# A factorization kernel on one core: the 16 pairs inside the duos become one unit at the end of each tile

### What does this kernel compute?

```python
e = jnp.stack([tbl_0[ids[:, 0]], ..., tbl_31[ids[:, 31]]], axis=1)   # 512 x 32 x 64
rows, cols = np.triu_indices(32, k=1)                                 # 496 pairs of fields
p = e[:, rows, :]
q = e[:, cols, :]
pij = jnp.einsum('bpe,dpe,bpd->bp', p, kernel, q)                     # kernel 64 x 496 x 64
z = pij @ W.T + b                                                     # to 256
h = jnp.concatenate([z, dense_ctx], axis=1)
h = jnp.maximum(h @ W_top1 + b_top1, 0.0)                             # to 512
h = jnp.maximum(h @ W_top2 + b_top2, 0.0)                             # to 256
y = h @ W_top3
```

### Which lines change?

The duos' own pairs no longer ride along: each tile gets a last unit, `OWN`, of 16 pairs, made by 16 matmuls of 64 columns (all from the rows 64 to 127 of the array) and one multiply that reads every second field. The other units become n fields wide in place of n + 1, and some are cut anew: 38 units a tile in place of 39. Who sums a unit, which a loop with weights chose before, now stands in a table of letters (D VectorE, A ScalarE, P GpSimd). ScalarE had 812 pairs and 64 own pairs of all tiles and has 896; GpSimd had 28 units of 412 pairs and has 25 of 388; VectorE had 672 and has 700. Of the last tile's gathers 17 in place of 14 are issued ahead of the pooled units of tile 2. The unit numbers of the tail's parts move by one.

```diff
@@ cut_units
-            rest = left - UNIT_FIELDS
             n = min(left, UNIT_FIELDS)
-            if left == UNIT_FIELDS or rest == 2 or rest == 4:
-                n = UNIT_FIELDS - 2
-            if left == UNIT_FIELDS and m == 4:
-                n = 4
-            units.append((m, i0, n, n == left))
+            if left - n == 2 or (left == UNIT_FIELDS and m == 4) or (i0 == 0 and m == 14):
+                n = 4 if m in (4, 14) else UNIT_FIELDS - 2
+            units.append((m, i0, n))
             i0, left = i0 + n, left - n
-    return units
+    return units + [(OWN, 0, DUOS // 2)]
...
-POOL_UNITS = ((), (31, 33, 35, 37), (9, 14, 17, 21, 25, 29, 33, 35, 37), (5, 7, 9, 11, 14, 17, 20, 21, 23, 25, 27, 29, 31, 33, 35))
+SUMMED_BY = ("DADADADDADADADAADAADADADADADAADADADADD",
+             "DADADADDADADADADDADAADADADADADPAPAPADP",
+             "DADADADDADADAPADPADAAPADAPADDDPAPAPADP",
+             "DADADADPAPAPAPADPADPAPAPAPAPDDPAPAPADD")
+POOL_UNITS = tuple(tuple(u for u in range(UNITS) if by[u] == "P") for by in SUMMED_BY)
+ACT_UNITS = [{u for u in range(UNITS) if by[u] == "A"} for by in SUMMED_BY]
...
-EARLY_GATHERS, GATHERS_EACH = (32, 32, 14, 0), (0, 0, 3, 0)
+EARLY_GATHERS, GATHERS_EACH = (32, 32, 17, 0), (0, 0, 3, 0)
...
-ACT_UNITS = share_sums()
...
-LATE = 31
+LATE = 30
...
@@ TensorE
-                at, width = first_column(2 * m) + i0 * DIM, (n + extra) * DIM
...
-                for half in range(2):
-                    own = slice(half * DIM, (half + 1) * DIM)
-                    done = pe.matmul(t_ps[g % T_BUFFERS][:, half, 0:width], rows[own, m, :],
-                                     k_sb[own, at:at + width], start=True, stop=True)
-                if u == 0:
+                if m is OWN:
                     pe.wait_ge(k_first_loaded, 16)
-                    done = pe.matmul(t_ps[g % T_BUFFERS][:, 1, width:width + DIM], rows[DIM:2 * DIM, 0, :],
-                                     k_first[DIM:2 * DIM, :], start=True, stop=True)
+                    for c in range(DUOS):
+                        half, at = divmod(c * DIM, n * DIM)
+                        column = first_column(2 * c) + 2 * c * DIM
+                        kernel_of = k_first if c == 0 else k_sb[:, column:column + DIM]
+                        done = pe.matmul(t_ps[g % T_BUFFERS][:, half, at:at + DIM], rows[DIM:2 * DIM, c, :],
+                                         kernel_of[DIM:2 * DIM, :], start=True, stop=True)
+                else:
+                    at, width = first_column(2 * m) + i0 * DIM, n * DIM
+                    for half in range(2):
+                        own = slice(half * DIM, (half + 1) * DIM)
+                        done = pe.matmul(t_ps[g % T_BUFFERS][:, half, 0:width], rows[own, m, :],
+                                         k_sb[own, at:at + width], start=True, stop=True)
...
@@ VectorE
-                width = (n + extra) * DIM
-                factor = emb[tile % 2][:, i0 * DIM:i0 * DIM + width]
-                done = dve.tensor_tensor(
-                    product[g % PRODUCT_BUFFERS][:, 0:2 * width].rearrange("p (h x) -> p h x", h=2),
-                    t_ps[g % T_BUFFERS][:, :, 0:width],
-                    factor.unsqueeze(1).to_broadcast([ROWS, 2, width]), ALU.mult)
-                if u == 0:
-                    done = dve.tensor_tensor(own_pair(g), t_ps[g % T_BUFFERS][:, 1, width:width + DIM],
-                                             emb[tile % 2][:, 0:DIM], ALU.mult)
+                width = n * DIM
+                t = t_ps[g % T_BUFFERS][:, :, 0:width].rearrange("p h (i e) -> p h i e", e=DIM)
+                if m is OWN:
+                    factor = emb[tile % 2][:, :].rearrange("p (h i two e) -> p h i two e", h=2, two=2, e=DIM)[:, :, :, 0, :]
+                else:
+                    factor = emb[tile % 2][:, i0 * DIM:i0 * DIM + width].rearrange("p (i e) -> p i e", e=DIM)\
+                        .unsqueeze(1).to_broadcast([ROWS, 2, n, DIM])
+                done = dve.tensor_tensor(product_view(g), t, factor, ALU.mult)
...
@@ ScalarE
-                for half, i in ((half, i) for half in range(2) for i in range(n) if by_act(g)):
+                for half, i in ((half, i) for half in range(2) for i in range(n)):
                     terms, at = product_view(g)[:, half, i, :], COLUMNS[u] + half * n + i
                     done = act.activation(terms, terms, ACT.Copy, accum_out=act_ps[:, at:at + 1])
-                if extra:
-                    terms, at = product_view(g)[:, 1, n, :], COLUMNS[u, "own"]
-                    done = act.activation(terms, terms, ACT.Copy, accum_out=act_ps[:, at:at + 1])
-                if u == 0:
-                    at = COLUMNS["first"]
-                    done = act.activation(own_pair(g), own_pair(g), ACT.Copy, accum_out=act_ps[:, at:at + 1])
```

More of the change, by code:

```diff
@@ L39, in cut_units @@
         while left:
-            rest = left - UNIT_FIELDS
             n = min(left, UNIT_FIELDS)
-            if left == UNIT_FIELDS or rest == 2 or rest == 4:
-                n = UNIT_FIELDS - 2
-            if left == UNIT_FIELDS and m == 4:
-                n = 4
-            units.append((m, i0, n, n == left))
+            if left - n == 2 or (left == UNIT_FIELDS and m == 4) or (i0 == 0 and m == 14):
+                n = 4 if m in (4, 14) else UNIT_FIELDS - 2
+            units.append((m, i0, n))
             i0, left = i0 + n, left - n
-    return units
+    return units + [(OWN, 0, DUOS // 2)]
+OWN = None
 UNITS_OF = cut_units()
@@ L58, in first_unit @@
 def first_unit(m):
-    return next(u for u, unit in enumerate(UNITS_OF) if unit[0] == m)
-POOL_UNITS = ((), (31, 33, 35, 37), (9, 14, 17, 21, 25, 29, 33, 35, 37), (5, 7, 9, 11, 14, 17, 20, 21, 23, 25, 27, 29, 31, 33, 35))
+    return next(u for u, unit in enumerate(UNITS_OF) if unit[0] == (m or OWN))
+SUMMED_BY = ("DADADADDADADADAADADAADADADADAADADADADD",
+             "DADADADDADADADADDADAADADADADADPAPAPADP",
+             "DADADADDADADAPADPADAAPADAPADDDPAPAPADP",
+             "DADADADPAPAPAPADPADPAPAPAPAPDDPAPAPADD")
+assert all(len(by) == UNITS for by in SUMMED_BY)
+POOL_UNITS = tuple(tuple(u for u in range(UNITS) if by[u] == "P") for by in SUMMED_BY)
+ACT_UNITS = [{u for u in range(UNITS) if by[u] == "A"} for by in SUMMED_BY]
+assert all(later <= earlier for earlier, later in zip(ACT_UNITS, ACT_UNITS[1:]))
 POOL_LEVELS = (32, 16, 8)
 POOL_LAG = 5
-EARLY_GATHERS, GATHERS_EACH = (32, 32, 14, 0), (0, 0, 3, 0)
+EARLY_GATHERS, GATHERS_EACH = (32, 32, 17, 0), (0, 0, 3, 0)
 assert sum(a + b * len(c) for a, b, c in zip(EARLY_GATHERS, GATHERS_EACH, POOL_UNITS)) >= (TILES - 1) * FIELDS
-assert all(not UNITS_OF[u][3] for units in POOL_UNITS for u in units)
 def pooled(g):
     return g >= 0 and g % UNITS in POOL_UNITS[g // UNITS]
[L79 to L102, removed]
-ACT_UNITS = share_sums()
 def by_act(g):
@@ L124, in lay_columns @@
         begin = at
[L125 to L129, removed]
         for tile in reversed(range(TILES)):
@@ L146, in column_runs @@
 def column_runs():
-    runs = [(pair(1, 0), COLUMNS["first"], 1)]
-    for u, (m, i0, n, extra) in enumerate(UNITS_OF):
-        runs += [(pair(2 * m + half, i0), COLUMNS[u] + half * n, n) for half in range(2)]
-        if extra:
-            runs.append((pair(2 * m + 1, 2 * m), COLUMNS[u, "own"], 1))
+    runs = []
+    for u, (m, i0, n) in enumerate(UNITS_OF):
+        if m is OWN:
+            runs += [(pair(2 * c + 1, 2 * c), COLUMNS[u] + c, 1) for c in range(DUOS)]
+        else:
+            runs += [(pair(2 * m + half, i0), COLUMNS[u] + half * n, n) for half in range(2)]
     split = []
@@ L173 @@
 DVE_ORDER = [v for g in range(TOTAL) for v in sums_behind(g)]
-ACT_ORDER = [g for g in range(TOTAL) if by_act(g) or UNITS_OF[g % UNITS][3]]
+ACT_ORDER = [g for g in range(TOTAL) if by_act(g)]
 POOL_ORDER = [g for g in range(TOTAL) if pooled(g)]
@@ L186 @@
 AHEAD_FROM = 8
+OWN_DUO_0_WITH = 5
 ROWS_AT = {7: 2, 14: 3, 28: 0, 34: 1}
 NEXT_TILE_FROM = 28
-TAIL_PARTS = {5: (0, 0, 4), 9: (1, 0, 2), 10: (1, 2, 4), 11: (1, 4, 6), 12: (1, 6, 8), 16: (2, 0, 3), 17: (2, 3, 6),
-              18: (2, 6, 9), 19: (2, 9, 12), 23: (3, 0, 2), 24: (3, 2, 4), 25: (3, 4, 6), 26: (3, 6, 8), 31: (4, 0, 2)}
+TAIL_PARTS = {5: (0, 0, 4), 9: (1, 0, 2), 10: (1, 2, 4), 11: (1, 4, 6), 12: (1, 6, 8), 15: (2, 0, 3), 16: (2, 3, 6),
+              17: (2, 6, 9), 18: (2, 9, 12), 22: (3, 0, 2), 23: (3, 2, 4), 24: (3, 4, 6), 25: (3, 6, 8), 30: (4, 0, 2)}
 TAIL_STEPS = (BLOCKS, D1 // 128 * BLOCKS, H1 // 128 * 3, H2 // 128 * 4, H2 // 128)
@@ L205, in jobs_at @@
         for group in range(FIRST_GROUPS):
-            at = max(0, first_unit(max(1, group * per)) - (group * per >= AHEAD_FROM))
+            at = max(0, first_unit(group * per or OWN_DUO_0_WITH) - (group * per >= AHEAD_FROM))
             if at == u:
@@ L351, in product_view @@
         def product_view(g):
[L352 to L356, removed]
             n = UNITS_OF[g % UNITS][2]
-            at = 2 * (n + 1) * DIM
```

(37 more changed lines are left out.)

### What does the profiler show before the change?

How to read it: one execution, slowest core, us unless ns; L and a number is a source line. 1 busy time by engine, 2 the same in 40 slices (tenths; PEclk the granted TensorE clock), 3 DMA queues, 4 the chain that set the end, 5 groups by cost and what they waited for, 6 DMA issues and landing times.

```text
span 254.6 us, 4955 instructions
## 1 busy us (share of the span) xinstructions
PE 203.3 (80%) x952; PEld 100.3 (39%) x952; DVE 206.4 (81%) x250; ACT 205.6 (81%) x1826; POOL 185.6 (73%) x218
## 2 busy tenths in 40 slices
PE   0378867968677999997977999967775999999766
PEld 0224322333233455442343555423232546553355
DVE  0135989998999998999998978789986877899941
ACT  2016798898899999999989998997779388589951
POOL 5777777777777777777887788888893675599900
PEclk9999979788999999999979999999996899999988
DMA  4456999512111111111001100000000000000000
GB/s 103 129 170 212 311 329 341 128 43 49 43 42 26 30 26 27 27 33 26 10 3 28 27 21 15 17 18 17 20 11 3 4 0 1 0 3 1 0 3 0
DMA packets 10271, 14.61 MB, mean 57 GB/s; under 512 B 4209, under 2 KB 5601, under 8 KB 10242
## 3 DMA queue, kind: packets, MB, share of 16 engines
q1 hardware_dynamic: 6146, 10.10, 12.4%
q0 software_dynamic: 4096, 4.20, 7.0%
HBM read 14.28 MB, written 0.00 MB: 56 GB/s over the span
## 4 chain that ended last, share of the span: by engine, by line
POOL 58%; issue 16%; PE 12%; ACT 10%; DVE 2%; DMA 1%; DVEq 0%
POOL emb L397 48%; POOL product L409 11%; ACT product L628 8%; PE t_ps L499 5%; PE t_ps L541 1%; DVE product L587 1%; PE job_ps L460 1%; PE job_ps L453 1%; DMA ids_sb<-ids 1%; PE job_ps L464 1%; PE job_ps L439 1%; ACT product L631 0%; DVE pij L574 0%; PE act_ps L550 0%; PE job_ps L550 0%
## 5 line engine op out<-in xcount | busy, mean ns | idle before, releaser
L628 ACT ACTIVATE product<-product 128x64 f32<-128x64 f32 x812 | 174.6, 432 | 13.1 <-DVE product L587 13.1
L587 DVE TENSOR_TENSOR product<-t_ps,emb 128x1024 f32<-128x1024 f32 (+4 forms) x156 | 155.1, 1022 | 32.8 <-PE t_ps L499 18.6
L499 PE MATMUL t_ps<-k_sb,emb_t 64*128 64x512 f32 (+5 forms) x624 | 149.9, 585 | 24.9 <-DVE product L587 13.3
L628 ACT ACTIVATION_READ_ACCUMULATOR product<-product 128x1 f32 x812 | 167.6, 346 | 0.0
L397 POOL DMA_INDIRECT emb<-tbl,ids_sb x128 | 121.0, 945 | 38.9 <-issue 36.6
L499 PEld LDWEIGHTS t_ps<-k_sb,emb_t 64*128 64x128 f32 x624 | 57.1, 200 | 80.0 <-issue 57.8
L409 POOL TENSOR_TENSOR product<-product 128x256 f32<-128x256 f32 (+5 forms) x84 | 63.9, 767 | 17.0 <-DVE product L587 12.5
L574 DVE TENSOR_REDUCE pij<-product 128x16 f32<-128x128 f32 (+5 forms) x86 | 61.6, 723 | 6.3 <-POOL product L409 6.3
L617 ACT COPY emb_t<-job_ps 128x128 f32<-128x128 f32 (+1 forms) x28 | 14.1, 505 | 22.4 <-PE job_ps L434 22.3
L434 PE MATMUL job_ps<-ident,emb 128*128 128x128 f32 x64 | 14.9, 329 | 14.6 <-DMA emb<-tbl,ids_sb 11.2
L631 ACT ACTIVATE product<-product 128x64 f32<-128x64 f32 x60 | 26.0, 442 | 0.1
(11 more groups left out here) (42 smaller groups left out, 50.4 us busy)
## 6 DMA issues: line engine op xcount, KB each, us to landing
emb<-tbl,ids_sb POOLq DMA_INDIRECT x128, 2.4
k_sb<-k_cols SPq DMA_DIRECT2D x2, 496.0 KB, 7.8
k_sb<-k_cols SPq DMA_DIRECT2D x2, 464.0 KB, 6.3
k_sb<-k_cols SPq DMA_DIRECT2D x2, 432.0 KB, 4.0
k_sb<-k_cols SPq DMA_DIRECT2D x2, 400.0 KB, 6.4
k_sb<-k_cols SPq DMA_DIRECT2D x2, 368.0 KB, 5.4
k_sb<-k_cols SPq DMA_DIRECT2D x2, 336.0 KB, 3.4
k_sb<-k_cols SPq DMA_DIRECT2D x1, 608.0 KB, 5.5
```

Source lines behind the costliest of these rows:

```text
L499: done = pe.matmul(t_ps[g % T_BUFFERS][:, half, 0:width], rows[own, m, :], k_sb[own, at:at + width], start=True, stop=True)
L587: done = dve.tensor_tensor(product[g % PRODUCT_BUFFERS][:, 0:2 * width].rearrange("p (h x) -> p h x", h=2), t_ps[g % T_BUFFERS][:, :, 0:wi ...
L628: done = act.activation(terms, terms, ACT.Copy, accum_out=act_ps[:, at:at + 1])
```

### How long did it take before?

| what | value |
|---|---|
| median of 3 runs | 256.95 us (255.94 to 257.03) |
| profiled execution, its time | 256.46 us |
| its span in the trace | 254.6 us |
| PE busy (matmuls) | 203.3 us, 80% |
| DVE busy | 206.4 us, 81% |
| ACT busy | 205.6 us, 81% |
| POOL busy | 185.6 us, 73% |
| mean granted TensorE clock | 0.953 |

### What was predicted before the run?

VectorE was taken to set the pace where the change acts; -5.2 (its work) - 2 (GpSimd waits) + 3.6 (own unit on TensorE) + 0.4 (last multiply and reduce) gave about -3.2 us, so 253.8 us, range 249.0 to 259.0.

### Faster or slower?

Change in run time: +8.1%.

The changed kernel takes 277.0 us (276.16 to 279.68, four runs) against 256.46 us for the kernel before beside it: a ratio of 1.081, 95% interval 1.077 to 1.085. It is slower by some 20 us.

The account below looks back on a forecast made before the run.

Parts of the forecast that it names:

- mostly inside its idle time: ScalarE, whole kernel: 20 more pairs at 3.28/16 us each, 4.1 us, mostly absorbed while it would stand idle.
- some 3.5 us of TensorE: Own unit's 16 matmuls on TensorE: 7.2 us if the 32 weight loads ran one by one; overlapped, estimated at half.
- what three PSUM buffers would hide: Tile ends: the buffers hide most of the own unit's TensorE time; about 0.9 us shows at each of four, +3.6 us.
- the way to slower: Tile ends: serial weight loads, pooled last unit delaying the next tail, 2 us more each, ScalarE late: 261 us; slower 0.24.
- 5.2 forecast: VectorE's multiplies: 4.0 us from fewer column groups over 4 tiles and 1.2 us from eight fewer instructions, -5.2 us.
- the 2 us counted on: VectorE's waits for GpSimd, 6.3 us between 60 and 240 us: three fewer pooled units take back 2 us.
- 0.4 us more: End of the kernel: the last multiply and reduce are 0.4 us longer.

### Why was the prediction wrong?

The forecast was 253.8 us (249 to 259), a little faster; the kernel took 277.0 us, against 256.5 before. The gains came about as forecast, and two costs were missed or mis-sized. A unit, below, is a group of up to 16 pairs, 38 a tile, taken in order; the own unit is the new last one.

**Main cause: ScalarE's share was priced by its sum, not by where it stands.** The step that failed was that 20 more pairs on ScalarE would lie "mostly inside its idle time". ScalarE is not only a summing engine here: it copies TensorE's transposes and tail results out of a single PSUM buffer, in order with the sums. The new table of letters, which says who sums each unit, gives it units 19, 20, 22, 24 and 26, all of 16 pairs, at 0.205 us a pair or 3.3 us a unit (before, units 18, 20, 22, 24 and 26 with 60 pairs and three own ones in place of these 80), and in tile 1 it works off 64 pairs in one piece for 13.13 us. Then it begins unit 26's sums 4.6 to 5.1 us behind their products in tiles 0 to 2 (1.3 to 2.0 us in the kernel before), the copy comes late, TensorE waits 3.6 to 3.7 us for the buffer at unit 28, where it transposes the next tile's first rows, and VectorE up to 3.6 us for TensorE. With unit 19 alone given to VectorE in three tiles the kernel took 269.0 us, 8.0 us less, although VectorE got 48 pairs more; no other single edit took away as much of the 20.5 us. With unit 23 alone given to ScalarE in three tiles of the kernel before, that one went from 255.6 to 264.1 us. Both directions agree. In tile 0 a second thing adds to the lag, which the forecast did not name: the new cut puts the transposes of duo 14 into unit 28 as well, where they and the next tile's first need the same buffer (units 30 and 28 before). With unit 19 on VectorE TensorE still waited 3.01 us there. The Trainium skill ("TensorE: Matmul & The Clock Gate", section "Architectural detail: the array is 16× 32×32, not 1× 128×128") states that ScalarE's queue is a strict FIFO; the trace agrees, with the step that empties the buffer at 122.76 us right behind the sums that end there.

**Second cause: the own unit's matmuls, priced rightly and hidden wrongly.** The own unit was put at some 3.5 us of TensorE; it took 3.75 us, and 5.23 us in the last tile, where the clock fell in the middle of it. The failing term was what three PSUM buffers would hide: 0.9 us a tile was to show, 3.6 in all, and VectorE waited 1.1 to 3.3 us before the own unit, 8.0 in all. With two wide matmuls in their place, 1.13 us for both (own pairs left out), the kernel took 271.3 us, 5.7 us less. The starts of the 32 passes in tile 1 lie from 135.38 to 138.86 us, so 112 ns apart; in the last tile, behind 253.2 us at the lower clock, 213 ns. The Trainium skill (same page, section "LDWEIGHTS (loading the stationary operand)") gives a weight load as columns / 1.2 ns whatever the rows, by which 128 columns would take 107 ns, an estimate; the 112 ns at the higher clock are near it. That the loads set the pace is not shown, as no run here changes them alone.

**The two add.** With both, two wide matmuls and unit 19 on VectorE, the kernel took 262.7 us, 14.3 us less. Of the 7 us left to the kernel before, swapping the last two letters of tiles 1 and 2 (so that VectorE and not GpSimd sums the own unit there) gave 2.8 us and moving duo 14's transposes two units earlier, out of unit 28, some 1.5 us more, to 258.4 us; these two steps are about as large as the spread of the runs. The last 2.8 us were not followed up. That a pooled last unit would hold up the next tile's tail, 2 us at each end, had been named as part of the way to slower. Little of that is shown: of VectorE's waits of 2.9 us at the start of tiles 2 and 3 the swap took 0.6 us each.

**What was right.** VectorE lost 4.0 us of work against 5.2 forecast, and the 6.3 us of waits for GpSimd are gone, more than the 2 us counted on. Up to duo 13 the four tiles were together 7.0 us faster. Behind it 27.0 us were lost.

**The clock.** The forecast did not reckon with a change of it. The granted clock fell from 0.953 to 0.888; at half speed that is (1 - 0.888) x 2 x 274.4 = 61 us at 1.2 GHz against 24 us. Two wide matmuls alone, or unit 19 moved alone, left it at 0.885 while the time fell (the changed kernel's four runs have 0.863 to 0.888); both together brought it part of the way back, 0.921. So neither the small matmuls nor the waits that unit 19's letter caused account for it alone. What it costs over the whole kernel was not separated.

**Open.** From the start of the last multiply to the end the changed kernel needs 17.8 us and the kernel before 13.9, where the forecast had put 0.4 us more; with all four edits (wide matmuls, unit 19, the swap, duo 14) it was still 17.2. Four groups of TensorE's passes there are the same in the kernels. Before the change:

```profile
240.49 1.60 PE L513 MATMUL t_ps<-pij_t,w_pairs_sb 124*128 124x128 f32 x12 [1.44 <-ACT pij_t L674]
242.03 1.15 PE L528 MATMUL t_ps<-ctx_sb,w1c_sb 16*128 16x128 f32 x8
244.95 0.71 PE L513 MATMUL t_ps<-pij_t,w_pairs_sb 124*128 124x128 f32 x4 [0.36 <-ACT pij_t L685]
246.20 3.19 PE L541 MATMUL t_ps<-z_t,w1z_sb 128*128 128x128 f32 x16 [0.54 <-ACT z_t L687]
```

After it:

```profile
257.81 2.93 PE L483 MATMUL t_ps<-pij_t,w_pairs_sb 124*128 124x128 f32 x12 [0.57 <-ACT pij_t L637]
260.67 2.07 PE L498 MATMUL t_ps<-ctx_sb,w1c_sb 16*128 16x128 f32 x8
263.50 1.22 PE L483 MATMUL t_ps<-pij_t,w_pairs_sb 124*128 124x128 f32 x4 [0.36 <-ACT pij_t L648]
265.25 3.75 PE L511 MATMUL t_ps<-z_t,w1z_sb 128*128 128x128 f32 x16 [0.54 <-ACT z_t L650]
```

The granted clock is 1.00 over the first three groups before and 0.50 over all four after. They took 6.65 us and 9.97 us, so 3.3 us more (9.59 us with all four edits). Not all of that need be time of the kernel: before the change the first two groups ran while ScalarE was still summing its last pairs, up to 243.9 us. What lowers the clock there, and how much of the 3.9 us it makes, stays open.

### What carries over to other kernels?

An engine that both sums and frees a shared buffer has to be checked for its lag at every place where another engine waits for the buffer, not for its total: count the longest run of its work between two copies. Moving work from many small places to one unit also moves its cost to one place, where the few buffers ahead must cover all of it. And a change that gains in one stage is read stage by stage: here 7 us gained and 27 us lost showed up only when each tile was cut in two.

### What did the runs show of the hardware?

Matmuls of 64 columns with a new weight each on one half of the rows went at 112 ns a pass at the higher clock and at 213 ns at the lower: at the higher, 32 passes took 3.75 us where four passes of 512 columns took 1.13 us, for the same 1024 columns in PSUM. ScalarE's sum of 64 elements with the accumulator costs 0.205 us in a row, though each one's record shows 0.46 us, since they overlap.
